# A causal attention block with experts on one core: row of maxima, projection and expert bias rearranged

## The chip, the cores and the metric

The kernel runs on one core of a Trainium2 chip. A core has a matrix engine (TensorE, PE in the profile, with its weight loads as PEld), VectorE (DVE), ScalarE (ACT), GpSimd (POOL) and SyncE (SP, which here only issues DMAs). Each engine runs its own stream of instructions in order; they meet at semaphores. Matrix products go to PSUM, eight banks of 128 partitions by 512 fp32 values; all else lies in SBUF. The metric is device microseconds for one execution.

## The reference

One layer, 2048 tokens of 128 channels: attention with 16 heads of 64 (keys and values through a latent of 128), a layer norm, eight experts of which each token takes two, and another layer norm.

```python
latent_kv = x @ w_kv_down
k, v = split(latent_kv @ w_kv_up); q = x @ w_q            # 16 heads of 64
att = einsum('bqhd,bkhd->bhqk', q, k) * HEAD_SIZE ** -0.5
att = softmax(where(causal, att, -inf))
y = einsum('bhqk,bkhd->bqhd', att, v).reshape(Bx, Tx, HD) @ w_out
x = layernorm(x + y)
gate_logits = x @ Wg.T + bg                               # 8 experts
w, idx = top_k(gate_logits, 2); w = softmax(w)
h = relu(einsum('td,ehd->eth', x, W1) + b1)
y = einsum('eth,eoh->eto', h, W2) + b2
comb = (one_hot(idx) * w[..., None]).sum(axis=1)
x = layernorm(x + einsum('eto,te->to', y, comb))
```

## The kernel before

**Precision.** Nearly every product is taken in fp16 with operands split into a high and a low part; `mm3` makes three matmuls of it (high by high, high by low, low by high).

**Attention.** The 16 heads are worked in 8 pairs. The work of a pair is 72 units (36 for each head; a unit is a block of 128 keys for up to 512 queries), and a step of the loop stands for one unit. In step n PE makes the scores of unit n+1, then one item of side work, the sums over values of unit n-1 (`pv_hi`), more side work, and the low part of unit n-2 (`pv_lo`). ACT takes the exponential of each unit, DVE or POOL the low part of the result (`prob_rest`). Four chunks of 512 queries per head have an accumulator in banks 6 and 7 by turns: the first unit of a chunk *opens* it and must wait until DVE has normalised the chunk before the last one into `heads_out` (semaphore `normed`).

**Side work** is laid into the steps by a table: `ROW_AT`, `V_AT`, `QK_AT`, `TURNS` and the steps of the maxima. The softmax needs a bound on each row before its scores are made. So during one head's units PE makes the next head's scores once more in short (`max`, in four groups of banks, every third step from 9 to 36), DVE takes their maxima and makes `neg_max`; PE transposes it into a row (`row`, L533; twice for each head, half 0 and half 1), DVE copies it to `max_rows` (L1017), and ACT issues a DMA of 2 KB that brings it to the operands of the scores (`row_copy`, L845, two steps after the row's). The first score of a head needs half 0, the unit called `MID` half 1. `turn` (L538) transposes a chunk of `heads_out` for the output projection; ACT copies its high part, DVE its low part.

**SP's queue.** Once in a half pair SP copies a head's queries and keys from `pair_qk` to the operands (`lay_out`, L410 to L415): three copies that the maxima need, then three that only the scores need, of 256 KB, the first 512. ACT may not write the next `pair_qk` (at `QK_AT`, from step 13 on) before the copies of head 1 have landed (L807, L808). Its queue also carries the row and the next pair's weights `w_cur`.

**Behind the loop.** `project(c)` (L643) makes the output projection of 512 tokens with the weights as stationary operand, 512 columns wide, transposed; `read_proj` copies it on ACT, `back` transposes it on PE, and `first_norm` on DVE adds x and normalises. Then come the transposes of the result (`turn_x1`), the gate, the choice of experts on DVE, `turn_comb` and `bias` (the experts' bias weighted for each token, in fp32), and the expert layers `up` and `down`, 2.64 us for each of 32 pairs of chunk and expert.

## Time and profile before

Three runs took 841.74, 843.67 and 844.8 us, median 843.67. The profiled execution took 846.13 us, its span (first to last instruction) 843.6; the 2.5 us between lie around it.

| stretch, us | what runs | PE busy | granted clock |
|---|---|---|---|
| 112 to 607 | six pairs of heads, 82 to 83 us each | 97% | 1.00 |
| 607 to 698 | the last pair, with experts' weights | 96% | 1.00 |
| 698 to 730 | projection, first norm | 85% | 0.97 to 1.00 |
| 730 to 742 | gate, choice of experts | 63% | 0.90 |
| 742 to 753 | expert bias | 100% | 0.53 |
| 757 to 821 | expert layers | 100% | 1.00 |

How to read it: an engine's busy time is that of its instructions; PE's overlap in its pipeline, so the distance between starts is what one costs. The granted clock is the share of 2.4 GHz that TensorE was given, 1.00 or 0.50 at any moment.

### The profile page before, as it was taken

The numbers are of one execution on the slowest core, as the hardware profiler recorded it, in microseconds if no ns is written. First come the engines' busy times: TensorE is split into PE (matmuls) and PEld (weight loads), VectorE is DVE, ScalarE is ACT, GpSimd is POOL, SyncE is SP. The second block draws the span as 40 slices with busy tenths as digits, with TensorE's granted clock in tenths as the row PEclk, the third lists the DMA queues.
The fourth block names the chain that finished last, engine by engine and source line by source line (L and its number), as shares of the span: only waits on it lengthen the run. The fifth ranks groups of instructions, "written<-read, shape, count | busy, mean of one in ns | idle before, by whom it ended". The sixth has DMA issues, their size and how long they took to land. (4 is left out here: it accounts for less than half of the span.)

```text
span 843.6 us, 27470 instructions
## 1 busy us (share of the span) xinstructions
PE 792.8 (94%) x11069; PEld 499.9 (59%) x11069; DVE 668.6 (79%) x1679; ACT 469.1 (56%) x814; POOL 535.1 (63%) x536
## 2 busy tenths in 40 slices
PE   6799999999999999999999999999999999789994
PEld 2255666566656665656565656656665674467773
DVE  4988888888888888888888888888888732756678
ACT  4346665656666566556655666565665671334442
POOL 5738595768576867686777767676869690113331
PEclk9679999999999999999999999999999999969998
DMA  4620404040404130422033122402143000000001
GB/s 138 136 51 2 90 2 99 2 89 5 96 2 90 23 77 2 89 47 54 19 72 71 30 41 50 87 14 57 34 90 102 27 3 1 1 1 2 0 1 50
DMA packets 18775, 38.91 MB, mean 46 GB/s; under 512 B 2704, under 2 KB 10288, under 8 KB 18544
## 3 DMA queue, kind: packets, MB, share of 16 engines
q1 hardware_dynamic: 16608, 35.68, 19.0%
q8 instruction: 83, 1.36, 0.7%
q10 hardware_dynamic: 2064, 1.70, 0.6%
q14 instruction: 20, 0.16, 0.1%
HBM read 5.53 MB, written 1.05 MB: 8 GB/s over the span
## 5 line engine op out<-in xcount | busy, mean ns | idle before, releaser
L1271 POOL TENSOR_TENSOR prob_lo<-prob 128x512 f16<-128x512 f32 (+1 forms) x480 | 474.1, 1009 | 182.1 <-ACT prob L836 179.1
L836 ACT ACTIVATE prob<-bank 128x512 f32<-128x512 f32 (+1 forms) x576 | 328.2, 573 | 255.3 <-PE bank L576 238.8
L1007 DVE TENSOR_REDUCE part_max<-bank 128x1 f32<-128x512 f32 x384 | 238.4, 683 | 42.8 <-PE bank L526 41.1
L573 PE MATMUL bank<-ops 128*128 128x512 f16 (+3 forms) x640 | 223.0, 348 | 1.8 <-DMA ops<-max_rows 1.0
L576 PE MATMUL bank<-ops 96*128 96x512 f16 (+3 forms) x640 | 221.6, 351 | 0.0
L592 PEld LDWEIGHTS bank<-v_ext,prob 128*128 128x128 bf16 x2176 | 166.2, 99 | 83.2 <-issue 38.6
L592 PE MATMUL bank<-v_ext,prob 128*128 128x65 f16 x2176 | 213.6, 194 | 1.3 <-ACT prob L836 0.7
L593 PE MATMUL bank<-v_ext,prob 128*128 128x64 f16 x2176 | 212.2, 195 | 0.0
L593 PEld LDWEIGHTS bank<-v_ext,prob 128*128 128x128 bf16 x2176 | 157.2, 98 | 33.5 <-issue 0.3
L603 PE MATMUL bank<-v_ext,prob_lo 128*128 128x65 f16 x2176 | 159.8, 194 | 0.9 <-POOL prob_lo L1271 0.8
L1004 DVE CUSTOM_DVE_ANT_0 bank<-bank,mask_qk 128x128 f32<-128x128 f32 (+3 forms) x256 | 117.8, 523 | 11.4 <-PE bank L526 10.4
L603 PEld LDWEIGHTS bank<-v_ext,prob_lo 128*128 128x128 f16 x2176 | 105.6, 98 | 1.3 <-POOL prob_lo L1271 1.3
L1291 POOL TENSOR_TENSOR prob_lo<-prob 128x512 f16<-128x512 f32 x32 | 33.9, 1061 | 100.5 <-ACT prob L902 100.5
L526 PE MATMUL bank<-ops 64*128 64x512 f16 (+1 forms) x320 | 90.4, 359 | 2.5 <-DVE part_max L1007 1.7
L1035 DVE TENSOR_TENSOR prob_lo<-prob 128x512 f16<-128x512 f32 x96 | 66.2, 690 | 6.1 <-ACT prob L836 6.0
L576 PEld LDWEIGHTS bank<-ops 96*128 96x128 f16 x640 | 62.2, 97 | 12.9 <-issue 0.4
L573 PEld LDWEIGHTS bank<-ops 128*128 128x128 f16 x640 | 63.1, 99 | 3.4 <-ACT prob L836 3.0
L902 ACT ACTIVATE prob<-bank,b1T 128x512 f32<-128x512 f32 x64 | 40.9, 684 | 43.4 <-PE bank L476 43.4
L575 PE MATMUL bank<-ident,mask_qk 128*128 128x128 f16 x256 | 56.2, 220 | 0.0
L526 PEld LDWEIGHTS bank<-ops 64*128 64x128 f16 x320 | 19.4, 94 | 62.0 <-issue 53.0
L955 DVE SCALAR_TENSOR_TENSOR pair_qk<-bank,pair_qk 128x512 f16<-128x512 f32 x64 | 43.5, 683 | 8.5 <-ACT pair_qk L826 8.3
L1189 DVE SCALAR_TENSOR_TENSOR ops<-bank,w_all,ops 128x128 f32 (+1 forms) x128 | 36.1, 344 | 16.8 <-PE bank L476 16.6
(156 smaller groups left out, 1188.5 us busy)
## 6 DMA issues: line engine op xcount, KB each, us to landing
ops<-pair_qk SPq DMA_DIRECT2D x62, 256.0 KB, 5.1
ops<-pair_qk SPq DMA_DIRECT2D x15, 512.0 KB, 4.6
w2T<-pair_qk SPq DMA_DIRECT2D x8, 256.0 KB, 5.6
w1T<-pair_qk SPq DMA_DIRECT2D x7, 256.0 KB, 5.9
w_cur<-w_all ACTq DMA_DIRECT2D x7, 192.0 KB, 2.3
x_sb<-in_L_attn_x_dram SPq DMA_DIRECT2D x4, 256.0 KB, 4.8
oT<-in_L_attn_w_kv_up_dram SPq DMA_DIRECT2D x1, 1024.0 KB, 8.6
ops<-pair_qk SPq DMA_DIRECT2D x8, 128.0 KB, 2.9
```

The costliest lines, as they stand in the source:

```text
L526: last = nc.tensor.matmul(dst[:, 0:n], ops[h][r, QA, t * P:(t + 1) * P], keys[r, g * CH:g * CH + n], start=True, stop=True)
L573: nc.tensor.matmul(part, ops[h][:, KA, keys], ops[h][:, QA, qs], start=True, stop=False)
L575: nc.tensor.matmul(part[:, 0:P], mask_qk[:, CH - P:CH], ident16[:, :], start=False, stop=False)
L576: last = nc.tensor.matmul(part, ops[h][0:KB, KBS, keys], ops[h][0:KB, QB, qs], start=False, stop=True)
L592: nc.tensor.matmul(acc, lhs, v_ext[h][:, kb, 0:VW], start=fresh, stop=False, skip_group_check=True)
L593: nc.tensor.matmul(acc[:, 0:HD], lhs, v_ext[h][:, kb, VW:VX], start=False, stop=False, skip_group_check=True)
L603: last = nc.tensor.matmul(acc_of(c)[:, j, :], prob_lo[:, n % RING, at + (j - j0) * P:at + (j - j0 + 1) * P], v_ext[h][:, kb, 0:VW], start= ...
L836: nc.scalar.activation(prob[:, n % RING, 0:width], score_bank[n % 2][:, 0:width], ACT.Exp).then_inc(exps, 1)
L1004: ins = nc.vector.tensor_tensor_reduce(src[:, 0:n], src[:, 0:n], mask_qk[:, CH - n:CH], 1.0, NEG, ALU.add, ALU.max, accum_out=part_max[:, ...
L1007: ins = nc.vector.tensor_reduce(part_max[:, t, g:g + 1], src[:, 0:n], AX.X, ALU.max)
L1035: nc.vector.tensor_tensor(prob_lo[:, n % RING, 0:width], src, hi_of(src), ALU.subtract).then_inc(lo_dve, 1)
L1271: nc.gpsimd.tensor_tensor(prob_lo[:, n % RING, 0:width], src, hi_of(src), ALU.subtract).then_inc(lo_pool, 1)
```

## The change

Five things, each in the diff below.

1. Half 1 of each row moves from step 39 to 40 of a head, the last turn from 40 to 41. ACT's DMA of half 1 comes one step behind the row where it came two behind, so it stays in its step.
2. SP issues the three copies that only the scores need after the other head's half-1 row has landed, where it issued all six in one go.
3. The projection takes the tokens as stationary operand and the weights as moving one, 128 columns at a time, so it comes out by token. `read_proj` and `back` go; `first_norm` reads the projection itself, with the scale in the same operation. Each chunk has a bank of its own.
4. The weights of the experts per token (`comb`) and the bias b2 are split into two fp16 terms; `turn_comb` transposes both, `bias` is an `mm3`. Banks are read in pairs of 1024 fp16 columns, chunks 0 and 2 by ACT, 1 and 3 by DVE.
5. `up(0, 0)` waits for the sums of the first two chunks instead of `read_proj`.

```diff
-ROW_AT = (20, 39)
-ROW_COPY = 2
+ROW_AT = (20, 40)
+ROW_COPY = 2, 1
-TURNS = (13, 19, 31, 40)
+TURNS = (13, 19, 31, 41)
...
+        proj_bank = score_bank + acc_bank
...
-                lay_out(0, for_max[0], for_score[0], k_twin[0])
+                lay_out_for_max(0, for_max[0], k_twin[0])
+                sp.wait_ge(row_in[1], at(2 * DMA, 2 * DMA))
+                lay_out_for_score(0, for_score[0])
                 sp.wait_ge(scores, at(UB, UB))
-                lay_out(1, for_max[1], for_score[1], k_twin[1])
+                lay_out_for_max(1, for_max[1], k_twin[1])
+                sp.wait_ge(row_in[0], at(2 * DMA, 4 * DMA))
+                lay_out_for_score(1, for_score[1])
...
-                for j in range(PAIRS):
-                    cols = slice(j * T + c * CH, j * T + (c + 1) * CH)
-                    wcols = slice(j * C, (j + 1) * C)
-                    last = mm3(dst[:, :], wo[:, 0, wcols], wo[:, 1, wcols], oT[:, 0, cols], oT[:, 1, cols],
-                               start=(j == 0), stop=(j == PAIRS - 1))
+                for t in range(TPC):
+                    for j in range(PAIRS):
+                        toks = slice(j * T + c * CH + t * P, j * T + c * CH + (t + 1) * P)
+                        wcols = slice(j * C, (j + 1) * C)
+                        last = mm3(dst[:, t * C:(t + 1) * C], oT[:, 0, toks], oT[:, 1, toks], wo[:, 0, wcols], wo[:, 1, wcols],
+                                   start=(j == 0), stop=(j == PAIRS - 1))
                 last.then_inc(proj_done, 1)
-
-            def back(c):
-                pe.wait_ge(proj_read, c + 1)
-                if c >= 2:
-                    pe.wait_ge(res_done, c - 1)
-                for j in range(TPC):
-                    last = nc.tensor.transpose(bank[6 + c % 2][:, j * P:(j + 1) * P], attnT[:, c % 2, j * P:(j + 1) * P], ident[:, :])
-                last.then_inc(back_done, 1)
...
             def turn_comb(c):
                 if c >= 2:
-                    pe.wait_ge(combt_read, c - 1)
-                for j in range(TPC):
-                    last = nc.tensor.transpose(bank[2 + c % 2][0:EXPERTS, j * P:(j + 1) * P], comb[:, c * TPC + j, :], ident[:, :])
+                    pe.wait_ge(combt_read[c % 2], c // 2)
+                dst = bank[2 + c % 2][0:EXPERTS, :].bitcast(F16).rearrange("p (s t) -> p s t", s=2)
+                for s in range(2):
+                    for j in range(TPC):
+                        last = nc.tensor.transpose(dst[:, s, j * P:(j + 1) * P], comb16[:, s, c * TPC + j, :], ident16[:, :])
                 last.then_inc(combt_done, 1)
...
                 for j in range(TPC):
-                    last = nc.tensor.matmul(bank[6 + c % 2][:, j * C:(j + 1) * C], combT[:, (c % 2) * CH + j * P:(c % 2) * CH + (j + 1) * P], b2_sb[:, :],
-                                            start=True, stop=True)
+                    toks = slice(j * P, (j + 1) * P)
+                    last = mm3(bank[6 + c % 2][:, j * C:(j + 1) * C], combT[:, c % 2, 0, toks], combT[:, c % 2, 1, toks],
+                               b2_split[:, 0, :], b2_split[:, 1, :])
...
-            pe.wait_ge(proj_read, NCH)
+            pe.wait_ge(res_done, 2)
             up(0, 0)
...
-                    for item in rows[i - ROW_COPY] if i >= ROW_COPY else []:
-                        if item.work[0] == "row" and not is_first(item.work):
-                            row_copy(item)
+                    for half, later in enumerate(ROW_COPY):
+                        for item in rows[i - later] if i >= later else []:
+                            if item.work[0] == "row" and item.work[2] == half and not is_first(item.work):
+                                row_copy(item)
...
-                dve.wait_ge(back_done, c + 1)
-                nc.vector.tensor_tensor(x1[:, ts, :], bank[6 + c % 2][:, :].rearrange("p (t d) -> p t d", d=C), x_sb[:, ts, :], ALU.add) \
-                    .then_inc(res_done, 1)
+                dve.wait_ge(proj_done, c + 1)
+                nc.vector.scalar_tensor_tensor(out=x1[:, ts, :], in0=proj_bank[c][:, :].rearrange("p (t d) -> p t d", d=C), scalar=1.0 / WS,
+                                               in1=x_sb[:, ts, :], op0=ALU.mult, op1=ALU.add).then_inc(res_done, 1)
...
             dve.wait_ge(comb_ready, 1)
+            link(nc.vector.tensor_copy(comb16[:, 0, :, :], comb[:, :, :]))
+            nc.vector.tensor_tensor(comb16[:, 1, :, :], comb[:, :, :], comb16[:, 0, :, :], ALU.subtract).then_inc(comb16_ready, 1)
...
+            def read_comb(c):
+                dve.wait_ge(combt_done, c + 1)
+                if c >= 2:
+                    dve.wait_ge(bias_done, c - 1)
+                src = bank[3][0:EXPERTS, :].bitcast(F16).rearrange("p (s t) -> p s t", s=2)
+                nc.vector.tensor_copy(combT[:, 1, :, :], src).then_inc(combt_read[1], 1)
...
-            for c in range(NCH):
-                start_sum(c)
+            read_comb(1)
+            start_sum(0)
+            start_sum(1)
+            read_comb(3)
+            start_sum(2)
+            start_sum(3)
```

Three places show what moves. The first is PE's order in steps 75 to 77 of a pair, where half 1 of head 0's row stands (L533) and the last turn (L538); L573 and L576 are a score, L603 the low sums, bank 6 and 7 the accumulators. Before:

```order
L573 MATMUL bank0<-ops0 128x512
L576 MATMUL bank0<-ops0 128x512
L533 MATMUL bank4<-ident16,neg_max 8x128
...
L603 MATMUL bank6<-v_ext0,prob_lo 128x65 x2
L573 MATMUL bank1<-ops0 128x512
L576 MATMUL bank1<-ops0 128x512
L538 MATMUL bank5<-ident,heads_out 128x128 x4
L592 MATMUL bank7<-v_ext0,prob 128x65
```

After (the same lines are L586, L589, L546, L616, L551 and L605 here):

```order
L586 MATMUL bank0<-ops0 128x512
L589 MATMUL bank0<-ops0 128x512
...
L616 MATMUL bank6<-v_ext0,prob_lo 128x65 x2
L586 MATMUL bank1<-ops0 128x512
L589 MATMUL bank1<-ops0 128x512
L546 MATMUL bank4<-ident16,neg_max 8x128
L605 MATMUL bank7<-v_ext0,prob 128x65
...
L586 MATMUL bank0<-ops0 128x512
L589 MATMUL bank0<-ops0 128x512
L551 MATMUL bank5<-ident,heads_out 128x128 x4
```

The row now stands behind one more step of sums and scores, directly ahead of the first product into bank 7; the turn stands behind that step's sums.

The second is SP's queue for head 1 at the end of a pair, with what each copy waits for. Before:

```order
L410 DMA ops<-pair_qk 64x2x2048 [waits scores]
L411 DMA ops<-pair_qk 64x2048
L412 DMA w2T<-pair_qk 64x2048
L413 DMA ops<-pair_qk 64x2048
L414 DMA ops<-pair_qk 64x2048
L415 DMA ops<-pair_qk 64x2048
```

After:

```order
L413 DMA ops<-pair_qk 64x2x2048 [waits scores]
L414 DMA ops<-pair_qk 64x2048
L415 DMA w2T<-pair_qk 64x2048
L469 REGISTER_ALU
L420 DMA ops<-pair_qk 64x2048 [waits row_in0]
L421 DMA ops<-pair_qk 64x2048
L422 DMA ops<-pair_qk 64x2048
```

The last three copies now wait for the row of head 0 to land.

The third is ACT's queue at the end of a pair, where the copy of the last turn (`oT`) and the DMA of the row stand. Before:

```order
L826 ISA [waits work_done]
L826 ACTIVATE oT<-bank 128x512
L844 REGISTER_ALU
L845 DMA ops<-max_rows 1x8x128 [waits work_free2]
L835 REGISTER_ALU [waits pv_done]
L836 ACTIVATE prob<-bank 128x512 [waits scores]
```

After:

```order
L849 DMA ops<-max_rows 1x8x128 [waits work_free2]
L839 REGISTER_ALU [waits pv_done]
L840 ACTIVATE prob<-bank 128x512 [waits scores]
L804 REGISTER_ALU
L830 ISA [waits work_done]
L830 ACTIVATE oT<-bank 128x512
```

The row's DMA and an exponential now stand ahead of the turn's copy.

## Rows read from the trace of the kernel before

**Rows 1.** Stages: us, busy time (x instructions) by engine, PEclk, DMA share, GB/s

```profile
core 0: us, PE busy (x) PEld busy (x) DVE busy (x) ACT busy (x) POOL busy (x), PEclk, DMA share, GB/s
195.00:277.00 82.00, 79.64 (x1220) 49.97 (x1218) 69.77 (x167) 49.74 (x88) 58.73 (x60) 1.00 0.23 49
...
741.80:752.70 10.90, 10.87 (x49) 8.37 (x50) 2.98 (x5) 2.35 (x4) 0.00 (x0) 0.53 0.00 0
```

**Rows 2.** Waits of PE: who waited <- for whom: us, times, longest

```profile
PE bank L533 <- DVE neg_max L1028: 13.2, 15, 1.2
```

**Rows 3.** Time line of PE: start, us, line, operation, form [idle before <-releaser]

```profile
214.79 0.22 PE L533 MATMUL bank<-ident,neg_max 128*8 128x128 f16 x1 [1.24 <-DVE neg_max L1028]
215.93 0.63 PE L538 MATMUL bank<-ident,heads_out 128*128 128x128 f32 x4
...
176.73 0.19 PE L592 MATMUL bank<-v_ext,prob 128*128 128x65 f16 x1
```

**Rows 4.** Time line of DVE at the same two places

```profile
213.75 0.90 DVE L1028 TENSOR_SCALAR neg_max<-row_max 128x8 f16<-128x8 f32 x1
215.36 0.42 DVE L1047 TENSOR_TENSOR heads_out<-bank,recip 128x256 f32<-128x256 f32 x1
...
176.16 0.42 DVE L1047 TENSOR_TENSOR heads_out<-bank,recip 128x256 f32<-128x256 f32 x1
```

**Rows 5.** Time line of ACT's queue and PE: a row's DMA, scores at MID

```profile
259.65 0.65 ACTq L845 DMA_DIRECT2D ops<-max_rows  x1
...
264.33 0.38 PE L573 MATMUL bank<-ops 128*128 128x512 f16 x1 [0.41 <-DMA ops<-max_rows]
...
510.89 0.38 PE L573 MATMUL bank<-ops 128*128 128x512 f16 x1 [0.62 <-DMA ops<-max_rows]
...
593.37 0.38 PE L573 MATMUL bank<-ops 128*128 128x512 f16 x1 [0.39 <-ACT prob L836]
```

**Rows 6.** ACT's first QK copy of a pair; DMA issues (KB each, us to landing)

```profile
227.08 0.60 ACT L826 ACTIVATE pair_qk<-bank 128x512 f16<-128x512 f32 x1 [0.19 <-PE bank L476]
...
ops<-pair_qk SPq DMA_DIRECT2D x62, 256.0 KB, 5.1
...
w_cur<-w_all ACTq DMA_DIRECT2D x7, 192.0 KB, 2.3
```

**Rows 7.** Time line of PE: 48 matmuls of two projections; 24 of one `down`

```profile
699.32 0.38 PE L474 MATMUL bank<-oT,wo 128*128 128x512 f16 x1
...
709.68 0.60 PE L661 MATMUL bank<-ident,ops 128*128 128x128 f32 x4
...
737.08 0.22 PE L474 MATMUL bank<-w2T,prob 128*128 128x128 f16 x1
...
738.36 0.22 PE L476 MATMUL bank<-w2T,prob_lo 128*128 128x128 f16 x1
```

**Rows 8.** Time line of DVE, then PE, from the norms to the gate

```profile
719.67 0.69 DVE L955 SCALAR_TENSOR_TENSOR ops<-bank,ops 128x512 f16<-128x512 f32 x1
...
726.32 0.68 DVE L1104 TENSOR_TENSOR ops<-bank,x_sb 128x512 f32<-128x512 f32 x1
...
729.01 1.11 DVE L1097 TENSOR_SCALAR ops<-ops,w_all 128x128 f32<-128x128 f32 x4
...
734.70 0.29 DVE L1146 TENSOR_SCALAR w_all<-bank 128x128 f32<-128x128 f32 x1 [0.50 <-PE bank L476]
...
729.40 0.61 PE L474 MATMUL bank<-ops,w1T 128*128 128x512 f16 x1 [2.48 <-ACT prob L902]
729.80 0.63 PE L475 MATMUL bank<-ops,w1T 128*128 128x512 f16 x1
```

**Rows 9.** Time line of PE: the bias stretch and what follows it

```profile
741.80 1.25 PE L687 MATMUL bank<-ident,w_all 128*8 128x128 f32 x8 [3.22 <-DVE w_all L1168]
...
752.68 0.61 PE L474 MATMUL bank<-ops,w1T 128*128 x1
```

**Rows 10.** Costliest groups: weight loads, busy us, mean ns

```profile
L592 PEld LDWEIGHTS bank<-v_ext,prob 128*128 128x128 bf16 x2176 | 166.2, 99 | 83.2 <-issue 38.6
```

## What I predict, and how the number comes out

> **What bounds the kernel now.** I read the table of stages first, then the waits of the matrix engine (PE), then the time line around the places that the diff touches. In one pair of heads PE is busy 79.64 of 82 us at the full clock [rows 1]: it bounds the attention loop, and only time in which it stands still can be won there. The list of waits gives that time a name: 13.2 us in 15 waits for `neg_max` at L533 [rows 2]. The reader is to see next what follows such a wait. At 214.79 PE transposes the row of maxima after 1.24 us idle; at 215.93 it starts the turn of head outputs [rows 3]. On VectorE (DVE) `neg_max` ends at 214.65, and `heads_out`, which the turn needs, at 215.36 + 0.42 = 215.78 [rows 4]. So two waits stand in line behind one DVE chain, and the second ends 0.15 us after DVE is done. The other kind of place (head 1, 175.6 us) has the same pair: `heads_out` ends at 176.16 + 0.42 = 176.58 [rows 4], and PE opens the next accumulator at 176.73 [rows 3].
>
> After the loop PE no longer bounds alone. The tail is a chain PE, ScalarE (ACT), DVE, ending in the gate; then the expert bias, 10.90 us at a granted clock of 0.53 [rows 1].
>
> **1. Row and turn one step later: 0 us.** In the new order PE goes on past the place of the old wait with one step's attention sums and scores, about 0.8 us, and then meets the row's transpose. For head 0 that is at about 214.2, still before 214.65. The next instruction opens an accumulator bank, which needs the same `heads_out`: PE stands until 215.93 as before. What it has done by then is the same list less nothing: row and scores are before the wait in both, turn and sums behind it in both. For head 1 the row no longer waits at all (13.2 us less seven waits of 1.24 leave 0.57 for each of head 1's eight, less than a step), but the accumulator behind it opens at 176.73 all the same. Nothing in the diff moves `heads_out` on DVE: it stands ahead of the copy of the row in both orders. So the 13.2 us change their name and stay. Bounds: from a gain of all 13.2 us (rival A) to a loss, since DVE now does `turn(3)` in the same step in which PE and ACT make it, and waits about 1.3 us for ACT's half. Behind it stand the next normalisation and the v copies; the maxima that PE needs come three steps later, so I take 0 and keep 0.9 us a pair, 6 us, as the other end (rival C).
>
> **2. The row ahead of the score copies: -1.9 us.** ACT issues head 1's row at 259.65, and PE, due by then, starts the score that needs it at 264.33 [rows 5]: 4.7 us for 2 KB, while six large copies are under way. There are three such stalls, with idle times of 0.41, 0.62 and 0.39 us [rows 5]; a 128x512 matmul is shown 0.38 us long but takes 0.216 us of the stream (699.32 to 709.68 are 48 of them [rows 7]), so each stall is 0.16 us more: 0.57 + 0.78 + 0.55 = 1.9 us. Now the three copies that only scores need are issued after the row has landed. Alone on ACT's queue 192 KB land in 2.3 us [rows 6], so the row should need no more, and the stalls go. The new SP waits hold nothing but these copies and the next layout, half a pair later.
> A rule speaks against this term. The trace shows 4.7 us in the crowd against 2.3 us for a far larger copy without it [rows 5, 6]. The Trainium skill, "DMA: Bandwidth & Descriptors", section on queues, rings and completion order, says that each DMA engine takes packets from the queues in turn; by that a row on ACT's queue stands behind few of SP's packets whatever their order, the term would be 0 and the sum 1.9 us smaller. I follow the row.
>
> **3. Projection by token: -3.7 us.** PE's part: 96 matmuls of 512 columns become 384 of 128. In the expert layers 24 of that form, with as many weight loads, start between 737.08 and 738.36 [rows 7]: 1.28 / 23 = 55.7 ns. So 384 x 55.7 = 21.4 us against 96 x 215.8 = 20.7. Removed are 16 transposes back (0.44 us per chunk) and four ACT copies, and the sums start straight from the projection.
> The chain: DVE's fourth normalisation starts at 726.32 [rows 8], straight behind the third, since the results come back late from PE. New: four projections and one transpose group end at 699.32 + 21.4 + 0.44 = 721.15; `turn_x1(1)` 0.44 and 0.2 to drain; an ACT copy 0.60 [rows 6] and a DVE copy 0.69 [rows 8] with 0.1 of hand-overs: 723.1. DVE is free by then: by the same count with three projections its third normalisation starts at 717.4 (behind `x1_lo(0)`) and takes 3.8 us as from 726.32 to 729.01 + 1.11 [rows 8]. So the fourth starts 3.25 us sooner, and the gate, read at 734.70 [rows 8], with it. In between the second expert block ran at the low clock: its matmuls start at 729.40 and 729.80, 0.40 us apart [rows 8], and the block took 2.5 us, where 6 x 0.216 = 1.3 would do. PE idled 2.48 us ahead of it [rows 8], and by my count idles about 2.2 now with full work before that, so the clock may stay up: then 4.1 us. Bounds 3.25 and 4.1; I take 3.7, as neither row is nearer.
> The row shows 55.7 ns a matmul with its load [rows 7]. The Trainium skill, "TensorE: Matmul & The Clock Gate", section "Back-to-back issue gap", gives about 81 ns as the sustained pace at 128 columns in a stream of load and matmul; by that page 31.1 us stand for 21.4, the fourth normalisation starts 6 us later than before, and the sum would be about 847 us. The trace disagrees with it here.
>
> **4. Expert bias in two fp16 terms: -1.0 us.** Added ahead of it on DVE: two 128x128 operations, 0.29 us each [rows 8] and 0.04 between, 0.65 us. PE idles 3.2 us before 741.80 already and the stretch runs at 0.53 [rows 1, 9], so I price at the low clock, twice 55.7 ns per 128 columns. Before: 741.80 to 752.68, 10.9 us [rows 9]. After, in line: 8 transposes 0.9; drain and ACT's read of 1024 columns 0.2 + 1.1 (twice 0.60, less one start); bias(0), 12 matmuls, 1.3; transposes 0.9; bias(1) 1.3; transposes 0.9; bias(2) 1.3, beside which DVE reads the last 1024 columns; bias(3) 1.3 and 0.1 of wait: 9.3. So 10.9 - 9.3 - 0.65 = 1.0. If PE has the full clock there, each count halves and the reads bound it: 3.9. The clock's return moves by up to 1.7 us of work either way with where the layers start. I take 1.0, the low clock being what the row shows.
>
> The steady expert layers and the end are untouched. **Sum**: 0 - 1.9 - 3.7 - 1.0 = -6.6 us. The profiled execution took 846.13 us for a span of 843.6; its median is 843.67, so 839.5 for that execution is 837.1 on the median: **837.0**.
>
> **Rivals.** A, the waits go as named: if DVE brings `heads_out` sooner once PE is not held at the row, up to 13.2 us more go, 824. For it stands the list of waits [rows 2], against it the 0.15 us between `heads_out` and PE [rows 3, 4]. 6 in 100.
> B, the row lands no sooner: term 2 is 0, 839.0. 10 in 100.
> C, the loop pays: DVE's wait inside the moved turn reaches PE, up to 0.9 us x 7 = 6 us, 843. Against it the slack of three steps. 12 in 100.
> D, slower: ACT's first QK copy of the next pair, at 227.08 [rows 6], overwrites what the delayed copies of head 1 still read, and waits for them. The row is issued at about 216.7; landed in 2.3 us, and three copies at 0.6 us apiece and 5.1 us to land [rows 6], gives 225.3. With a row that takes 4.7 us it is 227.7. It decides from 227.0 on; each us beyond is one for ACT, the scores and PE, in seven pairs: 2 us late is +14 - 6.6, 851. 8 in 100.
> E, slower: loads of weights set the pace of the projection. A load is shown 99 ns long [rows 10]: 38 us for 20.7, the fourth normalisation 13 us later, 854. Against it the 55.7 ns with as many loads [rows 7]. 4 in 100.
>
> **How the numbers follow.** The forecast has 60 in 100, by itself 833 to 840.5 (clock up in both places, or the low ends of 3 and 4). The range 831 to 844 takes in B and C and leaves out A, D and E. This kernel's runs tell a difference from 0.3%, 2.5 us. Faster: forecast, A, B and a little of C, 0.77; same: most of C, 0.12; slower: D, E, 0.11.
>
> **What would show it.** In the new profile the wait for `neg_max` falls to about 3 us and one for `heads_out` of the same size stands behind it, with pairs still 82 us apart; no score waits for `max_rows`; the fourth normalisation starts about 3.3 us sooner after the last turn; bias lasts 9 to 9.5 us at the low clock. A pair of 80 us, or an ACT wait at the QK copy, would make me wrong.

## The result, and the profile after

The changed kernel took 840.38 us (six runs, 839.92 to 841.36) against 843.25 for the kernel before in the same runs: a ratio of 0.997, 95% interval 0.9956 to 0.9985. The medians lie 2.9 us apart; the ratio makes it 2.5 us faster (1.3 to 3.7). Forecast were 6.6. The sign came, less than half of the size. The profiled executions differ by more, 843.6 to 838.3 us of span.

The waits of PE after (us, times, longest), which answer to [rows 2]:

```profile
PE bank L605 <- DVE heads_out L1048: 13.6, 15, 1.5
...
PE bank L546 <- DVE neg_max L1029: 3.5, 7, 0.5
```

The old wait has changed its name. The idle times shown add up to more than the 13.2 us of before, but what a pair takes hardly moves: an idle time that is shown is not what a step loses. The same pair of heads as in [rows 1], and the bias stretch (us, busy time by engine, granted clock, DMA share, GB/s):

```profile
195.00:277.00 82.00, 79.78 (x1234) 50.52 (x1231) 70.36 (x170) 50.02 (x89) 59.23 (x60) 1.00 0.23 49
...
737.56:747.02 9.46, 9.21 (x81) 7.90 (x81) 4.21 (x7) 2.02 (x2) 0.00 (x0) 0.50 0.00 0
```

A pair is still 82 us. The time line of DVE, PE and the queues at the end of head 0 and at `MID`, to be laid beside [rows 3 to 6]:

```profile
214.89 0.90 DVE L1029 TENSOR_SCALAR neg_max<-row_max 128x8 f16<-128x8 f32 x1
...
216.51 0.42 DVE L1048 TENSOR_TENSOR heads_out<-bank,recip 128x256 f32<-128x256 f32 x1
...
219.57 0.69 DVE L956 SCALAR_TENSOR_TENSOR oT<-bank,oT 128x512 f16<-128x512 f32 x1 [1.23 <-ACT oT L830]
...
215.93 0.22 PE L546 MATMUL bank<-ident,neg_max 128*8 128x128 f16 x1 [0.50 <-DVE neg_max L1029]
217.08 0.19 PE L605 MATMUL bank<-v_ext,prob 128*128 128x65 f16 x1 [0.93 <-DVE heads_out L1048]
...
217.68 0.65 ACTq L849 DMA_DIRECT2D ops<-max_rows  x1
...
219.39 0.46 SPq L420 DMA_DIRECT2D ops<-pair_qk  x1
...
228.23 0.60 ACT L830 ACTIVATE pair_qk<-bank 128x512 f16<-128x512 f32 x1 [0.20 <-PE bank L489]
...
260.79 0.64 ACTq L849 DMA_DIRECT2D ops<-max_rows  x1
...
262.65 0.46 SPq L420 DMA_DIRECT2D ops<-pair_qk  x1
...
264.90 0.38 PE L586 MATMUL bank<-ops 128*128 128x512 f16 x1
```

`heads_out` ends at 216.93, PE goes on 0.15 us later, as before. The row is issued at 217.68; SP, which waits for it, issues its copy at 219.39, so it landed within 1.7 us. The row for `MID`, which took 4.7 us before, is issued at 260.79 and SP goes on at 262.65, so it landed within 1.9 us. The score at `MID` no longer stands, and ACT's first QK copy waits for PE (0.20 us) as before and not for the delayed copies, so rival D did not come. New is DVE's idle 1.23 us in the turn at 219.57. New is also that the next pair's weights, which ACT now issues just behind the delayed copies (221.53, the last of them at 220.53), take 4.7 us to land (median of seven) for 2.3 [rows 6]; no wait of PE for them is shown in this trace:

```profile
w_cur<-w_all ACTq DMA_DIRECT2D x7, 192.0 KB, 4.7
```

Behind the loop, answering to [rows 8, 9]:

```profile
722.76 0.68 DVE L1105 SCALAR_TENSOR_TENSOR ops<-bank,x_sb 128x512 f32<-128x512 f32 x1
...
725.84 0.39 PE L487 MATMUL bank<-ops,w1T 128*128 128x512 f16 x1 [2.04 <-ACT prob L907]
726.07 0.38 PE L488 MATMUL bank<-ops,w1T 128*128 128x512 f16 x1
...
737.56 1.23 PE L692 MATMUL bank<-ident,w_all 128*8 128x128 f16 x10 [3.81 <-DVE w_all L1174]
```

The last score starts at 694.80 before and 694.48 after. Counted from there the fourth normalisation starts at 31.52 before and 28.28 after, and the second expert block runs at the full clock now (0.22 us between its matmuls, 0.40 before).

### The profile page after: what moved, and what is told of

Its sections match the earlier page's. It is cut to its first block and busy times, and to the rows that moved or that the text cites. A ratio compares the mean times of both kernels' runs of the same rounds, so it can differ in the third digit from the quotient of the medians.

```text
span 838.3 us, 28088 instructions
## 1 busy us (share of the span) xinstructions
PE 788.0 (94%) x11373; PEld 511.6 (61%) x11373; DVE 672.0 (80%) x1684; ACT 464.8 (55%) x809; POOL 535.6 (64%) x536
## 5 line engine op out<-in xcount | busy, mean ns | idle before, releaser
L605 PE MATMUL bank<-v_ext,prob 128*128 128x65 f16 x2176 | 213.6, 194 | 13.6 <-DVE heads_out L1048 13.6
L586 PE MATMUL bank<-ops 128*128 128x512 f16 (+3 forms) x640 | 223.1, 349 | 0.4 <-ACT prob L840 0.4
L605 PEld LDWEIGHTS bank<-v_ext,prob 128*128 128x128 bf16 x2176 | 166.9, 99 | 92.4 <-issue 34.1
L589 PE MATMUL bank<-ops 96*128 96x512 f16 (+3 forms) x640 | 221.6, 351 | 0.0
L616 PE MATMUL bank<-v_ext,prob_lo 128*128 128x65 f16 x2176 | 159.8, 194 | 0.9 <-POOL prob_lo L1287 0.8
L616 PEld LDWEIGHTS bank<-v_ext,prob_lo 128*128 128x128 f16 x2176 | 105.6, 98 | 1.3 <-POOL prob_lo L1287 1.3
L1036 DVE TENSOR_TENSOR prob_lo<-prob 128x512 f16<-128x512 f32 x96 | 69.5, 725 | 6.0 <-ACT prob L840 6.0
L589 PEld LDWEIGHTS bank<-ops 96*128 96x128 f16 x640 | 62.2, 97 | 12.9 <-issue 0.4
L586 PEld LDWEIGHTS bank<-ops 128*128 128x128 f16 x640 | 63.2, 99 | 1.7 <-ACT prob L840 1.4
```

The costliest lines, as they stand in the source:

```text
L586: nc.tensor.matmul(part, ops[h][:, KA, keys], ops[h][:, QA, qs], start=True, stop=False)
L589: last = nc.tensor.matmul(part, ops[h][0:KB, KBS, keys], ops[h][0:KB, QB, qs], start=False, stop=True)
L605: nc.tensor.matmul(acc, lhs, v_ext[h][:, kb, 0:VW], start=fresh, stop=False, skip_group_check=True)
L616: last = nc.tensor.matmul(acc_of(c)[:, j, :], prob_lo[:, n % RING, at + (j - j0) * P:at + (j - j0 + 1) * P], v_ext[h][:, kb, 0:VW], start= ...
L1036: nc.vector.tensor_tensor(prob_lo[:, n % RING, 0:width], src, hi_of(src), ALU.subtract).then_inc(lo_dve, 1)
```

## The experiments

All times are compared with runs of the kernel before on the same chip. Since these spread by 1% (78 runs of it in the first three series: 840.1 to 848.9), I read the parts from the traces. Three distances say most: from the ninth score to the last (the loop), from the fifth to the thirteenth score of a pair (head 0's end, which passes from one pair into the next; two expectations call the thirteenth the ninth by mistake), and from the last score to the end (the tail). In us, worked out from the starts in each trace; "row stalls" is what the scores that wait for a row's landing start late, "low" the time in the tail with TensorE at 1.2 GHz (what comes after 820 us, at the very end, left out); the bias stretch goes from the first transpose of `comb` to the first matmul behind the bias:

| traced execution | loop | row stalls | tail | low | bias stretch, granted clock |
|---|---|---|---|---|---|
| before | 639.5 | 1.97 | 148.8 | 17.1 | 10.9 at 0.53 |
| before, again | 638.4 | 0.79 | 146.4 | 17.1 | 6.5 at 1.00 |
| loop parts alone | 638.3 | 0.10 | 147.9 | 20.5 | 9.9 at 0.62 |
| tail parts alone | 638.7 | 1.12 | 145.5 | 17.1 | 9.2 at 0.52 |
| projection alone | 639.3 | 1.74 | 146.2 | 17.1 | 10.9 at 0.55 |
| before, PE kept busy | 638.6 | 1.06 | 143.1 | 3.4 | 6.5 at 0.99 |
| after | 638.2 | 0 | 143.8 | 13.7 | 9.5 at 0.50 |
| after, again | 638.1 | 0 | 143.2 | 17.1 | 8.1 at 0.68 |
| after, row and turn not moved | 637.6 | 0 | 143.9 | 13.7 | 9.1 at 0.53 |
| after, PE kept busy | 638.1 | 0 | 140.0 | 3.4 | 6.1 at 0.98 |

Three of these tails (before, again; tail parts alone; projection alone) hold a low stretch of 3.4 us that began at 697.6 to 699.7, under the start of the projection; the first normalisation came 1.6 to 1.7 us later there than in the other traces of the same projection.

**The kernel before once more.** No edit.

> The kernel before, unchanged, once more with a profile and times. The two profiles differ by 5.3 us in span (843.6 to 838.3) but the medians by 2.9 us. If the profiled execution of before was a long sample, this profile has a span of about 841 to 842 us, and one of the places that I priced is missing or smaller in it: the three stalls at MID (0.41, 0.62, 0.39 us idle), or the low clock under the second expert block (729.40 and 729.80, 0.40 us apart). If the missing time is in a term that was priced too high, the span is again about 843.6 with all of these places, and the 2.4 us must be sought in the kernel after.

Its profiled span was 840.5 us against 843.6: the first profile was a long one. Of its three stalls at `MID` [rows 5] one is left, and its bias ran at the full clock. Time line, then stages:

```profile
264.06 0.38 PE L573 MATMUL bank<-ops 128*128 128x512 f16 x1
...
510.66 0.38 PE L573 MATMUL bank<-ops 128*128 128x512 f16 x1 [0.64 <-DMA ops<-max_rows]
...
592.59 0.38 PE L573 MATMUL bank<-ops 128*128 128x512 f16 x1
```

```profile
728.80:743.04 14.24, 10.20 (x89) 7.13 (x89) 10.76 (x44) 6.47 (x11) 3.71 (x3) 0.64 0.01 1
743.04:749.53 6.49, 6.25 (x49) 4.93 (x49) 2.97 (x5) 2.24 (x4) 0.00 (x0) 1.00 0.00 0
```

The bias stretch of [rows 1] is 6.49 us here, where it was 10.9 at 0.53; the low clock fell on the choice of experts ahead of it instead. So the stalls and the bias in my sum were read from one execution of several kinds. The low clock under the second expert block is there again, 0.40 us between its matmuls and 2.48 us of idle PE ahead of it; with the projection by token alone (the last two lines, from the run below) it is gone:

```profile
730.32 0.61 PE L474 MATMUL bank<-ops,w1T 128*128 128x512 f16 x1 [2.48 <-ACT prob L902]
730.72 0.63 PE L475 MATMUL bank<-ops,w1T 128*128 128x512 f16 x1
...
728.36 0.39 PE L474 MATMUL bank<-ops,w1T 128*128 128x512 f16 x1 [2.04 <-ACT prob L883]
728.59 0.38 PE L475 MATMUL bank<-ops,w1T 128*128 128x512 f16 x1
```

Its twelve runs had a median of 846.29 us, ratio 1.0011 (0.9987 to 1.0034).

**The parts of the loop alone** (in short; head 1 is done in the same way).

```diff
-ROW_AT = (20, 39); ROW_COPY = 2;    TURNS = (13, 19, 31, 40)
+ROW_AT = (20, 40); ROW_COPY = 2, 1; TURNS = (13, 19, 31, 41)
-lay_out(0, for_max[0], for_score[0], k_twin[0])
+lay_out_for_max(0, for_max[0], k_twin[0])
+sp.wait_ge(row_in[1], at(2 * DMA, 2 * DMA))
+lay_out_for_score(0, for_score[0])
```

> The kernel before with the two parts that touch the attention loop alone: row and turn one step later, and the row ahead of the copies that only scores need. By my prediction -1.9 us (0 for the move, -1.9 for the stalls at MID). By the rival that the traces suggest, the move costs 0.1 us at head 0 of seven pairs (+0.7 us), and the stalls at MID that it takes away are those of one execution: between -1.2 and +0.7 us.

Ratio 1.0014 (0.9992 to 1.0037): no gain to be seen, and the forecast's -1.9 us stands outside its interval. In the trace the stalls are gone but for 0.10 us, and head 0's end takes 10.46 us a pair for 10.37.

**The parts behind the loop alone**, and **the projection alone**.

```diff
-last = mm3(dst[:, :], wo[:, 0, wcols], wo[:, 1, wcols], oT[:, 0, cols], oT[:, 1, cols],
+last = mm3(dst[:, t * C:(t + 1) * C], oT[:, 0, toks], oT[:, 1, toks], wo[:, 0, wcols], wo[:, 1, wcols],
-dve.wait_ge(back_done, c + 1)
+dve.wait_ge(proj_done, c + 1)
-pe.wait_ge(proj_read, NCH)
+pe.wait_ge(res_done, 2)
```

and, in the first of the two alone:

```diff
-last = nc.tensor.matmul(bank[6 + c % 2][:, j * C:(j + 1) * C], combT[:, ...], b2_sb[:, :],
+last = mm3(bank[6 + c % 2][:, j * C:(j + 1) * C], combT[:, c % 2, 0, toks], combT[:, c % 2, 1, toks],
+           b2_split[:, 0, :], b2_split[:, 1, :])
```

> The kernel before with the three parts behind the loop alone: projection by token, expert bias in fp16 terms, the changed wait ahead of the first expert block. By my prediction -4.7 us (-3.7 and -1.0); the two profiles show -5.0 us from the last score to the end. If the low clock under the second expert block is not in most executions of before, less: about -3 us.

> The kernel before with the projection by token alone (bias as before). By my prediction -3.7 us, with bounds of -3.25 (clock as before under the second expert block) and -4.1 (full clock there). By the rival that the gain depends on the clock of the stretch, about -2 us, and the bias stretch keeps its 10.9 us at a granted clock of 0.53.

Measured: 841.16 us, ratio 0.9963 (0.994 to 0.9986), and 841.8, ratio 0.9973 (0.9951 to 0.9996). Both are faster, by 0.4% and 0.3%, and both intervals hold forecast and rival. The bias stretch of the projection alone is 10.88 us at 0.55, as expected of it.

**The changed kernel once more, and without the move of row and turn.**

```diff
-ROW_AT = (20, 40); ROW_COPY = 2, 1; TURNS = (13, 19, 31, 41)
+ROW_AT = (20, 39); ROW_COPY = 2;    TURNS = (13, 19, 31, 40)
```

> The changed kernel once more. If its gain is a mean over executions that differ in where TensorE's clock is low, this one again has a loop of 638.2 us from the ninth score to the last (638.16 in the first profile; before had 639.52 and 638.39) and a tail of 143.8 to 145.5 us by how long the clock is low in it; median 839.5 to 841.5. If the first profile was the rule, tail 143.8 and median 840.4.

> The changed kernel with row and turn in their old steps (39 and 40). By the traces the move costs 0.09 us at head 0 of seven pairs (ninth score of the pair from the fifth: 10.46 against 10.37), so the loop is 0.6 us shorter here, 637.5 from the ninth score to the last, and head 0 is back at 10.37. By my prediction (0) there is no difference.

The changed kernel again: 841.62 us, ratio 0.9974 (0.9956 to 0.9992); its loop is the same to 0.04 us, its tail, 143.2 us, another one again, just outside what was expected. Without the move: 839.18 us, ratio 0.9939 (0.9915 to 0.9963), loop 637.55, head 0's end back at 10.37. So the move costs 0.6 us and the later copies alone give 1.35 (638.9 is the mean of the five loops with the old copies). The two ratios differ by 0.35%, more than the loop's 0.6 us; their intervals overlap, and the rest is left to the spread.

**Row or turn?** One execution each of the changed kernel with one of them back in its old step.

```diff
-ROW_AT = (20, 40); ROW_COPY = 2, 1; TURNS = (13, 19, 31, 41)
+ROW_AT = (20, 40); ROW_COPY = 2, 1; TURNS = (13, 19, 31, 40)
...
-ROW_AT = (20, 40); ROW_COPY = 2, 1; TURNS = (13, 19, 31, 41)
+ROW_AT = (20, 39); ROW_COPY = 2, 2; TURNS = (13, 19, 31, 41)
```

> The changed kernel with the turn back in step 40, the row still in step 40. The move of both costs 0.09 us at each head 0 (ninth score from the fifth, in all 10.46 against 10.37). If the row's place is the cause, 10.46 here as well; if the turn's, 10.37.

> The changed kernel with the row back in step 39 and its DMA two steps behind it, the turn still in step 41. If the turn's place costs the 0.09 us a pair, head 0 takes 10.46 here; if the row's, 10.37.

Head 0's end takes 10.62 us with the row moved alone and 10.41 with the turn moved alone. Neither expectation holds: it is not one of the two by itself. With both at 40 the turn, first in its step, waits for `heads_out`, and the row behind it (time line of PE, row moved):

```profile
218.31 0.63 PE L551 MATMUL bank<-ident,heads_out 128*128 128x128 f32 x4 [1.64 <-DVE heads_out L1048]
219.11 0.22 PE L546 MATMUL bank<-ident,neg_max 128*8 128x128 f16 x1
```

With the turn at 41 that is mended, and DVE's 1.23 us in the turn are left: the low part of the values (`v_ext`), which DVE makes behind it, ends 0.1 us late, and with it PE's product for the fourth of the next maxima. DVE and PE in the changed kernel, then without the move:

```profile
222.55 0.68 DVE L956 SCALAR_TENSOR_TENSOR v_ext<-bank,v_ext 128x512 f16<-128x512 f32 x1
...
223.12 0.38 PE L539 MATMUL bank<-ops 64*128 64x512 f16 x1
223.29 0.33 PE L539 MATMUL bank<-w2T,ops 64*128 64x384 f16 x1
...
222.46 0.69 DVE L955 SCALAR_TENSOR_TENSOR v_ext<-bank,v_ext 128x512 f16<-128x512 f32 x1 [0.25 <-ACT v_ext L830]
...
223.52 0.38 PE L539 MATMUL bank<-ops 64*128 64x512 f16 x1
223.57 0.32 PE L539 MATMUL bank<-w2T,ops 64*128 64x384 f16 x1
```

The fourth product starts 0.17 us behind the third in the one, 0.06 us after `v_ext` is done, and 0.05 us behind it in the other, where `v_ext` was done long before. With the turn moved alone DVE idles 0.80 us there, and the head's end is 0.04 us longer. So the cause is read from the times of these traces; no run changed it alone.

**PE kept busy behind the loop.** Matrix products that nothing reads, in a free bank, where PE waits.

```diff
+for _ in range(n): nc.tensor.matmul(bank[2][:, :], wo[:, 0, 0:P], oT[:, 0, 0:CH], start=True, stop=True)
 turn_x1(2)       # n ahead of it: 6 in the kernel before, 0 in the changed one
 up(1, 0)         # 10, 8
 gate(3)          # 4, 4
 turn_comb(0)     # 14, 16; and 2 x 3 in each at the loop's end
```

> The kernel before, with matrix products that nothing reads put where PE waits behind the loop (2 x 3 at the loop's end, 6, 10, 4 and 14 of 512 columns up to the experts' bias; nothing is left out). If the low clock there comes from PE's idle places, the low stretches behind the loop (17 to 20 us in three profiles) go or shrink, the bias takes 6.5 us or less in place of up to 10.9, and the time falls by 4 to 8 us. If it comes from elsewhere they stay, and the products cost up to 1 us.

> The changed kernel with such products (2 x 3 at the loop's end, 8, 4 and 16 behind it). If the clock stays up here and in the kernel before with products, their difference is what projection and bias are worth at one clock: the fourth normalisation 3.3 us sooner as predicted, the bias 0 to 1 us, 0.65 us for the split on DVE: -2.5 to -3.5 us, and the loop's -0.7. If the products do nothing: as the changed kernel.

The third kernel is the second with `comb`, `b2` and the bias as before, in fp32:

> The run with products behind the loop (changed kernel, 835.8 us; last score to end 139.97 us, the first transpose for the bias 43.08 behind the last score, the bias stretch 6.08 us) with the experts' bias as before, in fp32. If the bias in fp16 terms is worth 1 us, as I priced it, this one is 1 us later behind the bias. If its gain stood on the low clock alone: the first transpose 0.65 us sooner (no split on DVE: 42.4), the bias stretch 6.5 us, so 0.2 us sooner behind it (48.9 for 49.16), and the same time within what can be told.

Medians 840.9 (ratio 0.9974, 0.9955 to 0.9994), 835.77 (0.9909, 0.9882 to 0.9936) and, with the fp32 bias in it, 835.67 (0.9907, 0.989 to 0.9923). Of the 4 to 8 us expected of the kernel before, 2.2 came by its ratio (0.5 to 3.8), while the tail in its trace is 3.3 to 5.7 us shorter than without products. The change itself is worth 5.1 us between these two kernels, more than the 3.2 to 4.2 expected; of the 5.0 us by which their traces differ, 3.1 are tail, 0.5 loop, and 1.4 a loop that began sooner. The stretch ahead of the bias and the bias itself, in the kernel before with products:

```profile
721.00:740.03 19.03, 18.21 (x170) 10.64 (x168) 16.28 (x64) 7.46 (x14) 4.06 (x3) 1.00 0.00 1
740.03:746.53 6.50, 6.26 (x48) 4.92 (x49) 2.97 (x5) 2.24 (x4) 0.00 (x0) 0.99 0.00 0
```

The same two in the changed kernel with products:

```profile
718.00:735.55 17.55, 16.69 (x173) 10.30 (x171) 14.28 (x54) 6.77 (x12) 4.07 (x3) 1.00 0.00 1
735.55:741.63 6.08, 5.36 (x81) 4.40 (x81) 4.11 (x7) 2.02 (x2) 0.00 (x0) 0.98 0.01 3
```

And the bias in that with the old bias:

```profile
737.50:746.17 8.67, 8.43 (x49) 6.63 (x48) 2.91 (x5) 2.24 (x4) 0.00 (x0) 0.72 0.00 0
```

With PE kept busy the clock stays up to the end of the bias in the first two, which fits a clock that falls behind PE's idle places. They can be compared at one clock: the bias takes 6.50 and 6.08 us, and the split on DVE puts its start 0.52 us back (43.08 for 42.56 us behind the last score in the third). So at the full clock the bias in fp16 terms is worth nothing (+0.1 us), and the times with the new and the old bias are the same. In the third execution the clock fell under the bias all the same, from 741.4 on, though PE had been busy for 16.99 of the 17.50 us ahead of it. So its 8.67 us are not at one clock, and what made the clock fall there stays open.

**DVE's order at a head's end** (in short). Rival A of the prediction asked what happens if DVE brings `heads_out` sooner. Here it does.

```diff
+head_done = closes(n - LAG - 1, end) and (n - LAG) % NU == 0
+if head_done: sums(n - LAG - 1, u); normalise(n - LAG - 1, a)
 prob_rest(n, u)
+if head_done and held_maxima: held_maxima.pop()()      # row_max and neg_max, held since step 36
```

and in the second kernel also

```diff
-ROW_AT = (20, 40); ROW_COPY = 2, 1; TURNS = (13, 19, 31, 41)
+ROW_AT = (20, 41); ROW_COPY = 2, 0; TURNS = (13, 19, 31, 40)
```

> The changed kernel with DVE's order changed at the end of a head: the sums and the normalisation of the head's last chunk come first, then the low part of the exponentials, then the reduction to row_max and neg_max. PE's wait for heads_out at the opening product (13.6 us in 15 places) then falls, since heads_out is ready about 1.5 us sooner at head 0 and 1.0 at head 1; but PE still has the row ahead of that product (step 40) and waits there for neg_max, which is later now. Theory (DVE is late at these places, and the row's place decides what of it PE sees): loop 632 to 638 us from the ninth score to the last, most of the wait under neg_max again. Rival (the end of a head is bound elsewhere): 638.2 as before.

> The same DVE order with the row one step later still (41, its DMA at the end of that step) and the last turn back in step 40. Theory: neither wait is left in any size; 0.9 to 1.3 us at each of 15 places, loop 620 to 625 us, time about 822 to 828 us. Rival: PE meets the low part of unit 38 late instead, or the row lands late for the score at MID, and takes back more than half: loop 630 or more.

With the row still in step 40: ratio 0.9967 (0.9947 to 0.9986), a loop of 640.1 us, longer than I had allowed, and one wait again. PE's waits within its loop:

```profile
PE bank L546 <- DVE neg_max L1031: 18.0, 15, 1.3
```

With the row in step 41: 830.19 us, ratio 0.9833 (0.9804 to 0.9862), loop 628.2, 10 us less than after, though not the 620 to 625, nor the 822 to 828 of time, that I expected. The waits within its loop:

```profile
PE bank L616 <- DVE prob_lo L1048: 3.1, 8, 1.4
PE bank L546 <- DVE neg_max L1034: 2.0, 7, 0.3
```

And the end of head 0 there, time line of DVE, then of PE:

```profile
211.01 0.42 DVE L1060 TENSOR_TENSOR heads_out<-bank,recip 128x256 f32<-128x256 f32 x1
211.36 1.32 DVE L1048 TENSOR_TENSOR prob_lo<-prob 128x512 f16<-128x512 f32 x1
212.59 0.17 DVE L1032 TENSOR_REDUCE row_max<-part_max 128x8 f32<-128x32 f32 x1
212.80 0.17 DVE L1034 TENSOR_SCALAR neg_max<-row_max 128x8 f16<-128x8 f32 x1
...
212.73 0.30 PE L616 MATMUL bank<-v_ext,prob_lo 128*128 128x65 f16 x4 [0.24 <-DVE prob_lo L1048]
...
213.39 0.22 PE L546 MATMUL bank<-ident,neg_max 128*8 128x128 f16 x1
```

The row meets `neg_max` ready; PE waits 0.24 us for the low part of a unit, in place of 1.43 in two waits. Head 0's end takes 9.21 us for 10.46, as expected; head 1's gains only 0.26 us, since its row now waits for `neg_max` (2.0 us in 7 places above), and so the loop stops at 628 and not at 625. There the step that waited falls from 1.92 to 0.95 us between scores, and the next one, with the row, grows from 0.81 to 1.52, more than the 0.28 us of idle time shown; 0.62 us may be what `neg_max` takes longer there (0.79 for 0.17 us, last section), which no run tested.

**That kernel with PE kept busy, and products ahead of the loop too.** The products ahead of the loop are one for each of the maxima and rows there; the third kernel has none of these.

```diff
 do_work([0] * WORK_BANKS, item, None)
+if item.work[0] in ("max", "row"):
+    nc.tensor.matmul(score_bank[1][:, :], latT[:, 0, 0:P], latT[:, 0, 0:CH], start=True, stop=True)
```

> The kernel of the run before with products that nothing reads in PE's idle places behind the loop, as in the run of that name, and one behind each of the maxima ahead of the loop. If the clock stays up in both places, 6 us less behind the loop and up to 8 us less ahead of it (the low clock there lasted from 28 to 55 us): about 810 to 818 us. If the low clock ahead of the loop stays, about 817 to 822.

> The changed kernel with these products in both places, DVE's order unchanged. Against the run with products behind the loop alone (835.8 us): 6 to 8 us less if the low clock from 28 to 55 us comes from PE's idle places among the maxima; the same or up to 1 us more if it does not.

> The kernel with DVE's order changed and the row in step 41 (830.2 us), with products that nothing reads behind the loop alone. Those ahead of the loop held the clock up there but the loop began no sooner (ninth score at 55.7 and 56.9 us against 54.4 to 56.9 without). If so, about 825 us, 3 below the run with products in both places (828.2).

In both places: 828.16 us (ratio 0.9802, 0.9773 to 0.9832) with the new DVE order, 837.65 (0.9917, 0.9886 to 0.9947) with the old; behind the loop alone 827.4 (0.9809, 0.9786 to 0.9831), where I had said 825, and 835.77. Both expectations of 6 to 8 us ahead of the loop failed, although the clock stayed up there until 48.0 and 46.5 us (it was low for 6.8 us then, in place of 23.9). Two stages of the changed kernel with all the products:

```profile
31.00:48.00 17.00, 14.97 (x67) 5.10 (x66) 15.89 (x38) 2.07 (x4) 12.97 (x7) 1.00 0.55 116
48.00:55.00 7.00, 6.60 (x43) 2.70 (x42) 6.77 (x18) 1.19 (x2) 0.39 (x1) 0.51 0.01 2
```

The same stages of the changed kernel as it is:

```profile
31.00:48.00 17.00, 14.82 (x50) 4.08 (x51) 16.39 (x38) 2.11 (x4) 12.13 (x7) 0.50 0.52 110
48.00:55.00 7.00, 6.94 (x56) 3.35 (x56) 6.64 (x20) 1.79 (x3) 0.84 (x1) 0.51 0.01 2
```

DVE is busy 16 of the 17 us in both, and nearly all of the next 7: the maxima on DVE bound that stretch by its busy share, and the ninth score starts at 55.7 and 56.9 us with the products, at 53.4 to 56.9 in the traces without. What the clock from 48 us on would have given stays untested. The version with products behind the loop alone is the fastest of all by its median, 1.9% below the kernel before, though not told apart from 828.16.

## Why the prediction was wrong in size

1. **Row and turn, 0 forecast, +0.6 us measured.** The main claim holds: the 13.2 us changed their name, `heads_out` sets the end of the wait, a pair stays at 82 us, and DVE's order decides, as the 10 us show that came when it was changed and the row moved with it. The step that failed is the slack: I had seen the 1.3 us that DVE would wait in the moved turn (it is 1.23) and had taken its three steps of slack to cover them. They cover 1.1, as far as the traces tell. Rival C happened at a tenth of its price: 0.09 us a pair for 0.9.
2. **The row ahead of the score copies, -1.9 forecast, -1.35 measured.** The mechanism is as told: scores start 0.1 us late at most in the traces with the new order, and the row for `MID` lands within 1.9 us for 4.7. The step that failed is the count: three stalls of one execution were taken for the kernel's. Five traces with the old copies lose 1.97, 0.79, 1.74, 1.12 and 1.06 us, and I had the largest. By what I worked out from the rule that I weighed (the Trainium skill, "DMA: Bandwidth & Descriptors", section on queues, rings and completion order) the order of SP's copies would not have mattered; the traces say that it does.
3. **Projection by token, -3.7 forecast, -3.2 at one clock, more where the clock differs.** 384 matmuls and one group of transposes took 21.9 us (698.996 to 720.82), so 55.8 ns each and not the 81 ns of the Trainium skill, "TensorE: Matmul & The Clock Gate", section "Back-to-back issue gap". The chain is as told: the fourth normalisation came 3.24 us sooner. I had written 3.25, but my own terms add up to 723.18 and so to 3.14; that the number came to within 0.01 is luck. With PE kept busy the two kernels reach the bias, its split left out, 45.71 and 42.56 us behind the last score, 3.15 apart. What I put on top of it, half of a low clock under the second expert block, came in every trace of the table without products: 0.40 to 0.43 us between its matmuls in the three with the old projection, 0.21 to 0.23 in the five by token. There the bias begins 47.0, 49.0 and 47.3 us behind the last score with the old projection, 44.1 with the projection alone, and 43.1 and 43.4 in the changed kernel, with 0.52 of split in it. So this term was not too large up to there. A part of it was lost again behind it: from the end of the bias to the end it is 90.6 to 91.0 us in those three traces and 91.3 and 91.7 in the changed kernel, whose clock stays low for 4.1 and 5.1 us of it, and for 2.8 to 3.6 in the three.
4. **The bias, -1.0 forecast, +0.1 at the full clock.** Here the step "so I price at the low clock" failed. At the low clock it holds: 10.9 us became 9.05 to 9.46, less 0.52 for the split. But where the clock falls differs between executions of one program. The bias as it was before ran at 0.53, 1.00, 0.62 and 0.55 in four of them, 9.5 us in the mean, and the new one at 0.50, 0.68, 0.53 and 0.52 in four others, 8.95 in the mean: with the split that is next to nothing as well. My other end, 3.9 us, set a new bias at the full clock against an old one at the low clock: a difference of executions, not of kernels.

At one clock the four make +0.6 - 1.35 - 3.2 + 0.1 = -3.9 us, against -2.5 (1.3 to 3.7) and -2.2 (0.7 to 3.7) by the ratios of the two series and -5.1 between the medians with PE kept busy. As they ran without products, the traces have the tail 4.1 us shorter in the mean (three with the old tail; the changed kernel twice and once without the move), where 4.7 were forecast for it. At one clock the mis-sized terms account for 2.7 of the 4.1 us by which the forecast missed. The stalls and the old bias stood at the favourable end of what executions show, because the one that I read, 846.13 us, was slower than any of the three shown runs; I noted that and still took its stalls and its clock as they stood. What is left between these sums and the runs, one to two and a half microseconds, is not settled. It is of the size of two things that differ between executions: the start of the ninth score, 53.4 to 56.9 us in the traces without products ahead of the loop, and the low stretches of the tail.

## What to carry to other kernels

Before a stall or a slow stretch of one profile goes into a sum, ask whether the kernel has it in every execution: a wait on a DMA in a crowd, or work beside a falling clock, may not be there the next time. Where two waits stand in line behind one engine, moving the waiting instruction gains nothing; move the work of the engine that is late (10 us here), and give the row its new place together with it: with the old place the loop was 640.1 us. And an idle place of PE can cost more than its length where the clock falls behind it: filled with products that nothing reads, the tail of the kernel before was 3.3 to 5.7 us shorter.

## What the runs showed of the hardware that was not expected

- The granted clock fell at other places in executions of the same program: behind the loop of the kernel before at 728.8 and 742.5 us in one, at 698.5, 729.2 and 749.7 in the next. The Trainium skill, "TensorE: Matmul & The Clock Gate", section "What's actually happening", says that the point where the clock rises varies from run to run and puts the penalty of that ramp below 1% of a typical kernel's span; here the clock fell late in the kernel as well, and the median with PE kept busy in the tail lies 5.9 us, 0.7%, below the changed kernel's second series. It fell once within the loop, behind a wait of 1.64 us at 134.55 (the execution with the row moved): 0.57 in this stretch, and this first of seven head ends took 1.6 us longer than the others, which have the same wait.

```profile
136.00:140.00 4.00, 4.00 (x62) 3.32 (x60) 2.55 (x6) 1.80 (x3) 1.04 (x1) 0.57 0.34 71
```

- `neg_max`, 128x8 elements, takes 0.90 us at head 0 of the changed kernel, where a POOL operation is under way until 215.76 and it ends 0.03 us behind that, and 0.17 us at head 1, where none is. Ahead of the loop of the kernel before, beside a POOL TENSOR_SCALAR (31.57 to 34.34), it took 0.17 us at 32.51; POOL's operations at the heads' ends are TENSOR_TENSOR. With DVE's order changed it is the other way round: 0.17 at head 0, 0.79 at head 1, beside POOL.
- The time outside the span was 1.7 to 3.1 us in runs of the kernel before and 1.82 to 1.89 in all 18 of the changed one. In the series with the parts alone its mean is 2.29 us for the kernel before, in the changed kernel's second series 1.93 for before and 1.85 for the changed one. Its cause is open.
